# An AdaLN transformer kernel on one core: setup reordered, and the next batch's first scores placed between the down products

## The chip, the core and the metric

The kernel runs on one core of one Trainium2 chip. Its engines are named as in the profile: PE (TensorE, products and transposes), PEld (the weight loads of PE), DVE (VectorE), ACT (ScalarE), POOL (GpSimd) and SP (SyncE, which here only issues DMAs; "SPq"). Products land in PSUM, eight banks of 512 columns; everything else is in SBUF. The metric is the device time of one execution in microseconds (us).

## The reference, cut to what matters

Two layers on x of 4 batches, 512 tokens, 256 features. Layer 0, where the whole change lies:

```python
mod = (silu(c) @ wmod).reshape(4, 6, 1, -1)            # sa, ca, ga, sb, cb, gb
ga = sign(ga) * maximum(abs(ga), 0.25)                  # gb the same
h = layernorm(x) * (1 + ca) + sa
x = x + ga * attention(h)      # 16 heads of 16, causal, ALiBi bias, softmax, @ Wo + bo
h = layernorm(x) * (1 + cb) + sb
x = x + gb * ((silu(h @ wg.T) * (h @ wu.T)) @ wd.T)     # hidden 1024
```

Layer 1 has windowed attention (8 heads of 128) and a mixture of 8 experts with a shared one. It isn't changed but for one semaphore's name and its count.

## The kernel before, in words

Each engine has its own instruction stream, written by hand, and semaphores tie them together. In layer 0 the four batches run one after the other: a_core(b), the attention, then b_all(b), the feed-forward part. What can be done early for batch b+1 stands inside the work of batch b. The first three batches are a hardware loop (Fori).

**Exact scores.** q and k are each split into three bf16 parts: ACT makes part 0 (L577, semaphore a_p1), DVE the remainder (L869), ACT part 1 (L580, a_p2), POOL part 2 (L455, a_p3). There are four such tiles i, q and k of heads 0 to 7, then of heads 8 to 15. SP stacks the parts with 24 small DMAs a batch (`stack`, L322, 12 to each half of the heads) in qst and kst. A head's row maxima are needed before its exponentials: PE computes each head's scores once with the query on the partitions (`max_units`, L1337 with the mask at L1339: four units a head, of 512, 256, 128 and 384 columns), and DVE reduces each unit (`head_maxima`, L888). The maxima of a group of heads are turned by PE (`turn_max`, L1345), split in three parts by ACT, DVE, ACT and POOL (L585, L894, L587, L468) and sent by three DMAs (`max_rows`, L329) in three further rows of qst. Group 0 is heads 0 to 11, group 1 heads 12 to 15. Only then can PE make the scores with the key on the partitions, maximum already subtracted (`km_scores`, L1381 and L1383, eight products a head), which ACT exponentiates (L596). Four heads at a time `pv` (L1356) multiplies by v, DVE copies (L904), PE turns back (`turn`, L1368) and DVE normalises (L912, L914). Scores lie in two sets of three banks, so km_scores(h) waits for the exponential of head h-2; probabilities have eight places.

**Order around a batch's start.** In ffn_up(b) PE puts the 48 units of group 0 of batch b+1 between its products (L1269). ffn_down(b) (L1282, 64 instructions of 256 columns) has one turn_max among them. Then a_core(b+1) starts: km_scores(0) and (1), then heads 2 to 5 with the 16 units of group 1 among them in banks 6 and 7, turn_max, pv(0), and so on in groups: pv(n), two heads, turn(n), two heads. Near its end it turns the next batch's normalised x (xhat_T, L1233), projects q, k and v of b+1 (L1313, L1322), turns ctx, waits for ACT's copy (L605), and multiplies by Wo (L1428). b_all begins when DVE has normalised x again (L791).

**Setup, batch 0.** After the projections PE makes three row products of the modulation (`mod_row_products`, L1306: gates and the layer 1 scale), then the 48 units of group 0 in four banks with two blocks of modulation columns (`mod_columns`, L1293) between them, then turn_max. DVE makes the gate rows (`gate_rows`, L858, L861) after 24 units; SP sends the rows to DRAM (L342) and broadcasts them back (L345); DVE makes gabo, gate times output bias (L955). ACT and POOL split the feed-forward weights in high and low parts (L633, L478) once they are loaded.

## Time and profile before

| what | value |
|---|---|
| median of 3 runs | 1100.68 us (1100.08 to 1103.75) |
| the profiled execution's own time | 1098.13 us |
| its span, first to last instruction | 1096.3 us |
| PE busy | 1012.1 us, 92% |
| DVE busy | 571.6 us, 52% |
| ACT busy | 373.1 us, 34% |
| POOL busy | 175.4 us, 16% |
| mean granted clock of TensorE | 0.978 |

Busy time of PE is an upper bound on its work, since products are pipelined and their recorded durations overlap: what one costs is the distance between the starts of it and the next. The granted clock 1.00 is 2.4 GHz, 0.50 is 1.2 GHz.

### The profile page before, as it was taken

The numbers are of one execution on the slowest core, as the hardware profiler recorded it, in microseconds if no ns is written. First come the engines' busy times: TensorE is split into PE (matmuls) and PEld (weight loads), VectorE is DVE, ScalarE is ACT, GpSimd is POOL, SyncE is SP. The second block draws the span as 40 slices with busy tenths as digits, with TensorE's granted clock in tenths as the row PEclk, the third lists the DMA queues.
The fourth block names the chain that finished last, engine by engine and source line by source line (L and its number), as shares of the span: only waits on it lengthen the run. The fifth ranks groups of instructions, "written<-read, shape, count | busy, mean of one in ns | idle before, by whom it ended". The sixth has DMA issues, their size and how long they took to land.

```text
span 1096.3 us, 15965 instructions
## 1 busy us (share of the span) xinstructions
PE 1012.1 (92%) x5675; PEld 717.2 (65%) x5676; DVE 571.6 (52%) x1253; ACT 373.1 (34%) x675; POOL 175.4 (16%) x155
## 2 busy tenths in 40 slices
PE   6869999999999979898999999989999899999998
PEld 4535675657566647677877787777778656556665
DVE  4654755574477433456646565574566444333333
ACT  2245316512641443345324433543453221111110
POOL 2042100200120000031013002200310004133332
...
GB/s 280 230 115 37 85 3 0 76 39 1 0 115 0 2 18 136 122 43 1 1 1 1 19 0 0 19 0 0 0 135 1 111 369 78 65 86 78 75 80 15
DMA packets 50938, 66.81 MB, mean 61 GB/s; under 512 B 10813, under 2 KB 43454, under 8 KB 50382
## 3 DMA queue, kind: packets, MB, share of 16 engines
...
q8 instruction: 23, 0.38, 0.1%
q14 instruction: 15, 0.12, 0.0%
...
## 4 chain that ended last, share of the span: by engine, by line
PE 72%; DVE 11%; ACT 8%; issue 6%; DMA 1%; POOL 1%; SPq 0%; DVEq 0%; ACTq 0%; POOLq 0%
PE ps L1269 13%; PE ps L1552 9%; PE ps L1282 8%; PE ps L1711 7%; PE ps L1625 5%; PE ps L1728 3%; PE ps L1617 3%; PE ps L1356 3%; PE ps L1337 3%; PE ps L1313 2%; ACT arena L699 2%; PE ps L1381 2%; ACT arena L596 2%; DVE ssq L1013 2%; DVE arena L1022 2%
## 5 line engine op out<-in xcount | busy, mean ns | idle before, releaser
L888 DVE TENSOR_REDUCE small<-ps 128x1 f32<-128x512 f32 (+3 forms) x256 | 116.0, 487 | 45.9 <-PE ps L1339 39.9
L1552 PE MATMUL ps<-arena_parts,gates_bc_parts 128*128 128x512 f32 x384 | 109.2, 406 | 4.3 <-DVE arena L1022 3.7
L596 ACT ACTIVATE arena<-ps 128x1280 f32<-128x1280 f32 x64 | 76.5, 1235 | 69.7 <-PE ps L1383 69.6
L498 POOL TENSOR_TENSOR rnorm<-ssq,minus_half 128x8 f32<-128x8 f32 x32 | 52.7, 1646 | 241.8 <-DVE ssq L1016 241.8
L1552 PEld LDWEIGHTS ps<-arena_parts,gates_bc_parts 128*128 128x128 f32 x384 | 69.0, 188 | 24.2 <-DVE arena L1022 9.3
L1337 PE MATMUL ps<-arena 99*128 99x512 bf16 (+3 forms) x256 | 75.0, 325 | 10.3 <-DVE small L888 9.6
L1711 PE MATMUL ps<-arena,gates_bc 128*128 x184 | 83.0, 593 | 0.9 <-ACT gates_bc L745 0.5
L796 DVE SCALAR_TENSOR_TENSOR utmp<-ps,gates_bc 128x256 f32<-128x256 f32 x48 | 20.3, 422 | 121.7 <-PE ps L1625 72.2
L699 ACT ACTIVATE arena<-ps,nmax 128x192 f32<-128x192 f32 (+1 forms) x128 | 50.3, 404 | 93.0 <-DVE nmax L1000 93.0
L1269 PE MATMUL ps<-arena_parts,gates_bc_parts 128*128 128x512 f32 x240 | 76.9, 412 | 0.0
L1381 PE MATMUL ps<-arena 102*128 102x512 bf16 (+3 forms) x256 | 62.1, 307 | 9.3 <-DMA arena<-arena 5.4
L1617 PE MATMUL ps<-arena 128*128 128x128 f32 x448 | 57.9, 282 | 10.3 <-ACT WA L707 8.9
L1013 DVE TENSOR_REDUCE ssq<-arena 128x8 f32<-128x1024 f32 x32 | 39.0, 1220 | 53.9 <-ACT arena L675 53.3
L1617 PEld LDWEIGHTS ps<-arena 128*128 128x128 f32 x448 | 53.3, 194 | 17.7 <-DVE arena L1054 9.3
L1337 PEld LDWEIGHTS ps<-arena 99*128 99x128 bf16 x256 | 25.9, 102 | 57.0 <-DVE small L888 43.3
L1625 PE MATMUL ps<-arena,WA 128*128 128x256 f32 x256 | 58.3, 381 | 2.9 <-ACT WA L707 2.9
L1552 PE MATMUL ps<-arena_parts,WA_parts 128*128 128x512 f32 x192 | 59.5, 391 | 0.0
L675 ACT ACTIVATE arena<-ps 128x1024 f32<-128x1024 f32 x32 | 32.9, 1028 | 77.7 <-PE ps L1552 77.7
L1538 PE MATMUL ps<-arena,WA 128*128 128x192 f32 (+1 forms) x256 | 56.7, 336 | 1.5 <-ACT arena L668 1.2
L1196 DVE TENSOR_TENSOR arena<-arena,ps 128x512 f32<-128x512 f32 x23 | 15.8, 688 | 78.9 <-ACT arena L741 78.9
L1282 PE MATMUL ps<-WA,arena 128*128 128x256 f32 x256 | 56.4, 380 | 0.0
L1339 PE MATMUL ps<-maskq,identb 128*128 128x128 bf16 x256 | 56.3, 231 | 0.0
...
## 6 DMA issues: line engine op xcount, KB each, us to landing
...
```

Source lines behind the costliest of these rows:

```text
L596: ac.activation(probs[:, h % 8, :], banks(3 * (h % 2), 3)[:, 0:KM], ACT.Exp, scale=float(D0) ** -0.5).then_inc(s["a_exp"], 1)
L699: ac.activation(pr1[:, i % 2, hh, c0:], sc4[:, hh, c0:], ACT.Exp, bias=nmax1[:, i % 2, hh:hh + 1], accum_out=rsum1[:, i % 2, hh:hh + 1]).t ...
L888: v.reduce_max(rowmax[:, NT * h + qt:NT * h + qt + 1], ps[:, banks_of[u % len(banks_of)], 0:(qt + 1) * P], AX_X)\
L1013: v.reduce_sum(ssq[:, u % 2, :], sq[:, u % 2, :].rearrange("p (h d) -> p h d", h=H1), AX_X)\
L1269: last = mm(ps[:, 2 + i + 2 * (f % 3), :], a[:, c, f * P:(f + 1) * P], h[:, c, :], start=(m == 0), stop=(m == n - 1))
L1282: last = mm(ps[:, 6 + t // 2, (t % 2) * E:(t % 2 + 1) * E], gbuf[:, f, t * P:(t + 1) * P], dw[:, f, :], start=(f == 0), stop=(f == nf - 1))
L1337: mm(ps[:, bank, 0:(qt + 1) * P], qst[0:MAX_ROW, h, qt * P:(qt + 1) * P], kst[0:MAX_ROW, h, 0:(qt + 1) * P], start=True, stop=False)
L1381: mm(sc[:, at:at + KM_W[kt]], kst[0:STACK, h, kt * P:(kt + 1) * P], qst[0:STACK, h, kt * P:S], start=True, stop=False)
L1552: last = mm(ps[:, bank + half, :], h[:, c, t * P:(t + 1) * P], w[:, c, col + half * 512:col + half * 512 + 512], start=(i == 0), stop=(i = ...
L1617: last = mm(ps[:, 6, hh * P:(hh + 1) * P], v1[:, t - 1 + k, h * P:(h + 1) * P], pT1[:, w % 2, hh, k, :], start=(k == k0), stop=(k == 1))
L1625: last = mm(ps[:, 7, 0:E], oT1[:, t % 2, h, :], wo1[:, h, :], start=(h == 0), stop=(h == H1 - 1))
L1711: last = mm(ps[:, 1 + 2 * j + half, :], xsT[:, j, c, :], wgu[:, c, bass.ds(e * (2 * FE) + half * FE, FE)], start=(c == 0), stop=(c == KE - 1))
```

## The change

Setup. Each part of a tile is stacked as soon as that part is there, not after part 2. The unit ring starts before the row products, which now stand among the units. ACT copies the raw gate rows out of PSUM; DVE makes gate rows 0 after all 48 units, gate rows 1 after the units of group 1. SP sends the maxima first, then the rows. The group 1 units of batch 0 come before the loop, with km_scores 0 to 3 among and behind them. POOL makes the low parts of the feed-forward weights before the third part of the maxima, and gabo is POOL's now, behind both groups' maxima.

Loop. Between the 32 down products of batch b (m = 0 to 31) PE puts the 16 units of group 1 of b+1 in banks 0 and 1 (m = 0 to 15), turn_max of group 0 (m = 3) and of group 1 (m = 17), both in bank 2, and km_scores of heads 0 to 3 (m = 15, 23, 27, 31). ACT's and DVE's streams follow that order. In the core each pv is in two parts with a head between them; project_qk(b+1, 2) stands before the wait for ACT's copy of ctx. Transposed xhat goes to banks 3 and 4, and probabilities begin at place 4.

```diff
+
+EARLY = 4
+PROBS_AT = [(h + EARLY) % 8 for h in range(H0)]
 WO_BANK = (6, 7, 0, 1)
 F0 = 1024
...
-                    sp.wait_ge(s["a_p3"], 4 * b + i + 1)
-                    for r, part in enumerate(pt):
-                        sp.dma_start(st[r:r + STRIDE * (D0 - 1) + 1:STRIDE, HG * g:HG * g + HG, :], parts[:, i, part, :])\
-                            .then_inc(s[f"a_stack{g}"], 16)
+                    for part in range(3):
+                        sp.wait_ge(s[f"a_p{part + 1}"], 4 * b + i + 1)
+                        for r in range(STRIDE):
+                            if pt[r] == part:
+                                sp.dma_start(st[r:r + STRIDE * (D0 - 1) + 1:STRIDE, HG * g:HG * g + HG, :],
+                                             parts[:, i, part, :]).then_inc(s[f"a_stack{g}"], 16)
...
-            sp.wait_ge(s["rows_sb"], 4)
+            max_rows(0, 0)
+            sp.wait_ge(s["size_ready"], 6)
+            sp.wait_ge(s["rows_sb"], 2)
             for g in range(3):
                 sp.dma_start(mod_rows_d[0:1, 8 * g * E:8 * (g + 1) * E].rearrange("o (b n) -> (o b) n", b=B),
-                             mod_rows[:, g, :]).then_inc(s["rows_kept"], 16)
+                             mod_rows[g]).then_inc(s["rows_kept"], 16)
+            max_rows(0, 1)
             sp.wait_ge(s["rows_kept"], 16 * 3)
             sp.dma_start(gates_flat[:, 0:8 * E], mod_rows_d[0:1, 0:8 * E].to_broadcast([P, 8 * E]))\
                 .then_inc(s["g0_in"], 16)
-            max_rows(0, 0)
...
-                max_rows(b, 1)
                 stack(b + 1)
                 max_rows(b + 1, 0)
-            max_rows(B - 1, 1)
+                max_rows(b + 1, 1)
...
-            third_max_part(0, 0)
-            pool.wait_ge(s["gabo_done"], 1)
-            residual_bias(0, NT)
-
             for i, (raw, high, low) in enumerate(w0_pieces):
                 pool.wait_ge(s["w_high"], i + 1)
                 gp.tensor_tensor(low, raw, high, ALU.subtract).then_inc(s["w_low"], 1)
+            third_max_part(0, 0)
+            third_max_part(0, 1)
+            pool.wait_ge(s["gabo_done"], 1)
+            pool.wait_ge(s["g0_in"], 16)
+            gp.tensor_tensor(gabo, gates_bc[:, 0:8:2, :], bo_bc.unsqueeze(1).to_broadcast([P, B, E]), ALU.mult)\
+                .then_inc(s["gabo_done"], 1)
+            pool.wait_ge(s["gabo_done"], 2)
+            residual_bias(0, NT)
...
-                third_max_part(b, 1)
...
                 third_max_part(b + 1, 0)
-            third_max_part(B - 1, 1)
+                third_max_part(b + 1, 1)
...
-            def a_core(b, more):
-                for h in range(H0):
-                    if h == 6:
-                        max_parts(b, 1)
+            def exps(b, h0, h1):
+                for h in range(h0, h1):
                     act.wait_ge(s["a_s2"], H0 * b + h + 1)
                     if h >= 8:
...
-                    ac.activation(probs[:, h % 8, :], banks(3 * (h % 2), 3)[:, 0:KM], ACT.Exp,
+                    ac.activation(probs[:, PROBS_AT[h], :], score_banks(h)[:, 0:KM], ACT.Exp,
                                   scale=float(D0) ** -0.5).then_inc(s["a_exp"], 1)
+
+            def a_start(b):
+                max_parts(b, 0)
+                exps(b, 0, 1)
+                max_parts(b, 1)
+                exps(b, 1, EARLY)
+
+            def a_core(b, more):
+                exps(b, EARLY, H0)
...
+            act.wait_ge(s["in_wo0"], 32)
+            ac.activation(bo_bc, bo_bc, ACT.Copy, scale=4.0).then_inc(s["gabo_done"], 1)
             for u in range(2):
                 act.wait_ge(s["rows_ps"], u + 1)
                 ac.activation(size[u], ps[0:B, 2 + u, :], ACT.Abs, scale=0.5).then_inc(s["size_ready"], 1)
+                ac.copy(half_sign[u], ps[0:B, 2 + u, :]).then_inc(s["size_ready"], 1)
             act.wait_ge(s["rows_ps"], 3)
...
             max_parts(0, 0)
-            act.wait_ge(s["rows_kept"], 16 * 3)
+            exps(0, 0, EARLY)
+            max_parts(0, 1, 6)
...
-                max_parts(b + 1, 0)
+                a_start(b + 1)
...
+                    if beside_down is not None and t == NT // 2:
+
+                        dve.sem_inc(s[k + "_half"], 1)
+                        beside_down()
...
-                head_maxima(b, 1, (6, 7), 0, 4 * (H0 - MAX_HEADS[1][0]))
-                max_resid(b, 1)
...
+                        dve.wait_ge(s["rows_kept"], 16 * 3)
...
+                dve.wait_ge(s["g0_in"], 16)
...
-            head_maxima(0, 0, (0, 1, 4, 5), 0, 24)
-            for u in range(2):
-                gate_rows(u)
-            head_maxima(0, 0, (0, 1, 4, 5), 24, 40)
+            head_maxima(0, 0, (0, 1, 4, 5), 0, 40)
             dve.wait_ge(s["modT_ps"], 3)
             mod_out(0, 6)
             mod_out(1, 0)
             head_maxima(0, 0, (0, 1, 4, 5), 40, units)
+            gate_rows(0)
             max_resid(0, 0)
-            dve.wait_ge(s["in_wo0"], 32)
-            dve.wait_ge(s["g0_in"], 16)
-            dve.wait_ge(s["rows_sb"], 4)
-            v.scalar_tensor_tensor(out=gabo, in0=gates_bc[:, 0:8:2, :], scalar=4.0,
-                                   in1=bo_bc.unsqueeze(1).to_broadcast([P, B, E]), op0=ALU.mult, op1=ALU.mult)\
-                .then_inc(s["gabo_done"], 1)
-            dve.wait_ge(s["gabo_done"], 1)
+            head_maxima(0, 1, (6, 7), 0, 4 * (H0 - MAX_HEADS[1][0]))
+            gate_rows(1)
+            max_resid(0, 1, 6)
+
+            def last_heads(b):
+                head_maxima(b, 1, (0, 1), 0, 4)
+                max_resid(b, 0)
+                head_maxima(b, 1, (0, 1), 4, 4 * (H0 - MAX_HEADS[1][0]))
...
-                        after_up=lambda: max_resid(b + 1, 0))
+                        after_up=lambda: last_heads(b + 1), beside_down=lambda: max_resid(b + 1, 1))
...
-                    if t % 2 == 1:
-                        last.then_inc(s[k + "_o"], 1)
-                    if t == 0 and after_first is not None:
-                        after_first()
+                        if t % 2 == 1 and f == nf - 1:
+                            last.then_inc(s[k + "_o"], 1)
+                        if beside is not None:
+                            beside(nf * t + f)
...
+                def pv(n, half):
+
+                    if half == 0:
+                        pe.wait_ge(s["a_exp"], H0 * b + 4 * n + 4)
+                        if n >= 1:
+                            pe.wait_ge(s["a_oT"], 4 * b + n)
+                    for kt in ((0,), range(1, NT))[half]:
                         for j in range(4):
...
-                    last.then_inc(s["a_pv"], 1)
+                    if half == 1:
+                        last.then_inc(s["a_pv"], 1)
...
-                        pe.wait_ge(s["a_m2"], 2 * b + 2)
+                        pe.wait_ge(s["b_x"], NT * b + 1)
...
-                km_scores(0)
-                km_scores(1)
...
-                pe.wait_ge(s["b_x"], NT * b + 1)
-                for h in range(2, 6):
-                    km_scores(h, lambda i, h=h: max_units(b, 1, (6, 7), 4 * (h - 2) + i, 4 * (h - 2) + i + 1))
-                turn_max(b, 1)
-                pv(0)
-                km_scores(6)
-                km_scores(7)
-                turn(0)
...
-                km_scores(15)
-                turn(2)
+                for n in range(3):
+                    h = 4 * n + EARLY
+                    if n == 0:
+                        km_scores(b, h)
+                    km_scores(b, h + 1)
+                    if n == 0:
+                        pe.wait_ge(s["b_half"], b + 1)
+                        pe.wait_ge(s["a_m2"], 2 * b + 2)
+                    pv(n, 0)
+                    km_scores(b, h + 2)
+                    pv(n, 1)
+                    km_scores(b, h + 3)
+                    if n < 2:
+                        km_scores(b, h + 4)
+                    turn(n)
                 if more:
                     pe.wait_ge(s["xhat_ready"], NT * (2 * b + 2))
                     pe.wait_ge(s["a_exp"], H0 * b + H0 - 1)
-                    xhat_T(b + 1, 0, xhat, s["a_xT"])
-                pv(3)
+                    xhat_T(b + 1, 0, xhat, s["a_xT"], 3)
+                pv(3, 0)
+                pv(3, 1)
...
+                if more:
+                    project_qk(b + 1, 2)
...
                 if more:
-                    project_qk(b + 1, 2)
                     project_qk(b + 1, 3)
...
-                    ffn_down(b, 8, wdown, gT, "b", lambda: turn_max(b + 1, 0))
+
+                    def next_scores(m):
+
+                        if m < 4 * (H0 - MAX_HEADS[1][0]):
+                            max_units(b + 1, 1, (0, 1), m, m + 1)
+                        if m == 3:
+                            turn_max(b + 1, 0)
+                        if m == 15:
+                            km_scores(b + 1, 0)
+                        if m == 17:
+                            turn_max(b + 1, 1)
+                        if m == 23:
+                            pe.wait_ge(s["a_m2"], 2 * b + 4)
+                        if m in (23, 27, 31):
+                            km_scores(b + 1, (m - 19) // 4)
+
+                    ffn_down(b, 8, wdown, gT, "b", next_scores)
...
+            pe.wait_ge(s["a_r1"], 4)
+            ring = (0, 1, 4, 5)
+            max_units(0, 0, ring, 0, 8)
             pe.wait_ge(s["in_mod1"], 32)
-            pe.wait_ge(s["a_r1"], 2)
             mod_row_products(0)
+            max_units(0, 0, ring, 8, 14)
             mod_row_products(1)
-            pe.wait_ge(s["a_vc"], 1)
+            max_units(0, 0, ring, 14, 20)
+            pe.wait_ge(s["a_vc"], 2)
             mod_row_products(2)
-            pe.wait_ge(s["a_r1"], 4)
-            max_units(0, 0, (0, 1, 4, 5), 0, 8)
-            pe.wait_ge(s["a_vc"], 2)
+            max_units(0, 0, ring, 20, 26)
             mod_columns(0, range(6, 10))
-            max_units(0, 0, (0, 1, 4, 5), 8, 16)
+            max_units(0, 0, ring, 26, 32)
             mod_columns(1, range(4))
-            max_units(0, 0, (0, 1, 4, 5), 16, 4 * MAX_HEADS[0][1])
+            max_units(0, 0, ring, 32, 4 * MAX_HEADS[0][1])
+            pe.wait_ge(s["size_ready"], 6)
             turn_max(0, 0)
-            pe.wait_ge(s["size_ready"], 2)
-            pe.wait_ge(s["signs_done"], 2)
-            pe.wait_ge(s["rows_sb"], 4)
             pe.wait_ge(s["modT_done"], 6)
+            for m in range(4 * (H0 - MAX_HEADS[1][0])):
+                max_units(0, 1, (6, 7), m, m + 1)
+                if m >= 10 and m % 2 == 0:
+                    km_scores(0, m // 2 - 5)
+            km_scores(0, 3)
+            turn_max(0, 1, 6)
+            pe.wait_ge(s["rows_sb"], 2)
             pe.wait_ge(s["in_wo0"], 32)
```

Not shown: km_scores now stands outside a_core with the same eight products; banks, the place of the modulation rows (in xhat and utmp) and the names of some semaphores change with it.

## Rows read from the trace of the kernel before

**Rows 1.** Windows: length; busy PE, PEld, DVE, ACT, POOL; then PEclk, DMA share, GB/s.
```profile
0.00:65.00 65.00, 44.69 (x209) 27.53 (x210) 35.85 (x82) 15.10 (x23) 11.85 (x18) 0.82 0.69 219
...
177.70:277.70 100.00, 95.08 (x636) 61.73 (x635) 58.08 (x138) 37.55 (x48) 9.88 (x9) 1.00 0.12 32
...
36.00:40.00 4.00, 3.72 (x28) 2.78 (x27) 3.07 (x9) 0.00 (x0) 0.00 (x0) 0.75 0.66 174
```

**Rows 2.** Timeline of PE in setup: start, us, line, operation, [idle before <-releaser].
```profile
26.62 5.34 PE L1306 MATMUL ps<-arena,scT 128*4 128x256 f32 x24
32.50 0.38 PE L1337 MATMUL ps<-arena 99*128 99x512 bf16 x1 [0.54 <-DMA arena<-arena]
...
39.33 3.52 PE L1293 MATMUL ps<-scT,arena 128*128 128x4 f32 x16
...
59.20 0.48 PE L1345 MATMUL ps<-ident,small 128*128 128x128 f32 x1 [1.19 <-DVE small L888]
65.08 0.61 PE L1381 MATMUL ps<-arena 102*128 102x512 bf16 x1 [5.41 <-DMA arena<-arena]
...
77.73 1.71 PE L1356 MATMUL ps<-arena 128*32 128x512 f32 x16
```

**Rows 3.** Timeline of SP's DMA issues in setup.
```profile
21.34 16.21 SPq L322 DMA_DIRECT2D arena<-arena  x24
```

**Rows 4.** Timeline of ACT, twice in setup, once in the core of batch 1.
```profile
18.12 0.59 ACT L577 CAST arena<-ps 128x512 bf16<-128x512 f32 x1 [3.53 <-PE ps L1313]
...
49.01 3.88 ACT L633 CAST gates_bc_parts<-WA 128x1024 fp32r<-128x1024 f32 x4 [16.38 <-DMA WA<-in_wdown]
...
181.08 4.74 ACT L596 ACTIVATE arena<-ps 128x1280 f32<-128x1280 f32 x4 [2.28 <-PE ps L1383]
```

**Rows 5.** Timeline of DVE, twice in setup, once at batch 1's start.
```profile
46.63 0.66 DVE L858 TENSOR_SCALAR arena<-ps 4x512 f32<-4x512 f32 x1
...
49.26 6.43 DVE L888 TENSOR_REDUCE small<-ps 128x1 f32<-128x512 f32 x16
...
169.22 8.26 DVE L888 TENSOR_REDUCE small<-ps 128x1 f32<-128x512 f32 x16 [1.16 <-PE ps L1339]
```

**Rows 6.** Timeline of POOL in setup.
```profile
60.70 1.01 POOL L468 TENSOR_TENSOR arena<-arena 48x128 bf16<-48x128 f32 x1 [33.80 <-ACT arena L587]
...
63.97 9.26 POOL L478 TENSOR_TENSOR WA_parts<-WA,gates_bc_parts 128x1024 fp32r<-128x1024 f32 x4
```

**Rows 7.** Timeline of PE from the down products to pv(0) of batch 1.
```profile
152.20 3.67 PE L1282 MATMUL ps<-WA,arena 128*128 128x256 f32 x16
...
166.18 0.38 PE L1381 MATMUL ps<-arena 102*128 102x512 bf16 x1
...
177.80 2.36 PE L1356 MATMUL ps<-arena 128*32 128x512 f32 x32
```

**Rows 8.** Timeline of PE in ffn_up, the two entries behind a unit's mask product.
```profile
138.13 0.48 PE L1269 MATMUL ps<-arena_parts,WA_parts 128*128 128x512 f32 x1
138.45 0.63 PE L1269 MATMUL ps<-arena_parts,gates_bc_parts 128*128 128x512 f32 x2
```

**Rows 9.** Timeline of PE in the core of batch 1, from km_scores(6).
```profile
180.09 0.39 PE L1381 MATMUL ps<-arena 102*128 102x512 bf16 x1
...
180.89 0.38 PE L1381 MATMUL ps<-arena 102*128 102x512 bf16 x1
...
196.69 2.36 PE L1356 MATMUL ps<-arena 128*32 128x512 f32 x32
...
200.81 0.60 PE L1368 MATMUL ps<-ident,arena 128*128 128x128 f32 x4
```

**Rows 10.** Timeline of PE around the Wo products of batch 1.
```profile
204.81 3.72 PE L1428 MATMUL ps<-WA,arena 128*128 128x256 f32 x16 [0.73 <-ACT arena L605]
...
215.26 1.04 PE L1233 MATMUL ps<-ident,xhat 128*128 128x128 f32 x8
```

**Rows 11.** Timeline of DVE: x normalised again for b_all.
```profile
212.78 1.39 DVE L791 TENSOR_SCALAR xhat<-x_all,mean,rstd 128x256 f32 x4 [0.53 <-POOL rstd L435]
```

122 lines of the change are left out of this document (54 added, 68 removed).

## The prediction

> **What bounds the kernel now.** I read the busy shares first, then the windows, then the timelines of PE and of its releasers where PE stood idle. PE is the bound over the loop: in one period of exactly 100 us it is busy 95.1, DVE 58.1, ACT 37.6, at full clock [rows 1]. So what an edit is worth there is what it takes out of PE's stream: idle time, or waiting between dense work. Setup is different: in its 65 us PE is busy 44.7 with a mean granted clock of 0.82 [rows 1], and it ends with a chain of small steps, turn_max at 59.20 to the first km_scores at 65.08 [rows 2].
>
> Three places have something to give. (1) Setup: PE then does heads 0 to 5 and 16 units before batch 0's pv(0) starts at 77.73 [rows 2]. (2) A batch's start: from the down products at 152.20 to pv(0) at 177.80 is 25.6 us [rows 7]. Its end is paced by DVE: 16 reduces take it 8.26 us there, two banks deep [rows 5]. (3) The groups: from pv(0) at 177.80 [rows 7] to pv(3) at 196.69 [rows 9], 18.9 us, in which ACT's exponentials come in bursts.
>
> **Prices.** A head of km_scores costs PE 0.80 us (180.09 to 180.89) [rows 9]. A head of four units streams the same columns, so 0.80 too. The down products take 166.18 - 152.20 = 14.0 us [rows 7], one of the 32 then 0.44. A pv is 180.09 - 177.80 = 2.29 [rows 7, 9]. turn shows 0.60 for four transposes with the pipeline's tail [rows 9]; without the tail I take 0.45. xhat_T has eight, so 0.9.
>
> **A batch's start, three times.** On PE: 14.0 of down products, 16 units 3.2, heads 0 to 3 3.2, two turn_max some 0.2: 20.6 us. Do they wait? DVE: reduces at full supply cost 6.43/16 = 0.40 us [rows 5], while a down product plus its unit takes PE 0.44 + 0.20, so PE is the slower and DVE keeps up, even with the wait at m = 3 for ACT. km_scores(0) at m = 15, some 10.3 us after the start, wants the three rows. turn_max at m = 3 runs at about 2.9, and in setup that chain takes 65.08 - 59.20 = 5.9 us [rows 2]: landed by 8.8, 1.5 us spare. Queued behind it would be all of PE. The second chain starts at m = 17 and has until head 12. The x updates of the first two tiles stand on DVE behind the units and before the second remainder: 4 x 0.42, done well before m = 23. SP has sent its stacks long before. Exponentials 0 to 2 hide beside the down products; exponential 3 does not: km_scores(5) waits for it, some 1.2 us [rows 4] beginning at the end of head 3, of which head 4 covers 0.80, so 0.5 us of stall. Then 20.6 + heads 4 and 5 1.6 + 0.5 = 22.7 against 25.6: 2.9 saved.
>
> What that leaves out is the price of alternating. Behind a unit's 128-column mask product the next large product holds PE 0.32 us (138.13 to 138.45); the two after it show 0.63 together, 0.16 of it the pipeline's tail, so 0.24 each [rows 8]. The difference is 0.08: its weights cannot load under so short a product. Sixteen units and four heads cost 20 x 0.05 to 0.10. I take 1.1: **1.8 us saved a batch, 5.4 in all**, with bounds 0.9 and 2.9 for each.
>
> The Trainium skill ("TensorE: Matmul & The Clock Gate", "Step-by-step: what each phase is for") says that PE pulls a weight load ahead of running products, so that the next weights load while the present ones work; by that alternating would cost nothing and the saving would be 2.9. The rows disagree for a short product before a wide weight load, and I go by them.
>
> **The groups, four times.** From pv(0) to pv(3) PE must do three pv (6.9), ten heads (8.0), three turns (1.35) and xhat_T (0.9): 17.1 us, where 18.9 pass now. The rest is waiting: four exponentials come in one burst of 4.74 [rows 4], and the heads behind a turn wait for two of them. With a head between the parts of pv and two behind it, I followed every wait by hand with 1.2 us an exponential: km_scores(h) finds exponential h-2 done in each place, pv(n) finds exponential 4n+3 done, and ACT has 4.8 us of work in each 6.1. In the last batch there is no xhat_T, but pv(3) waits about as long for exponential 15. Three splits at 0.08 cost 0.25. Saved 18.9 - 17.35 = **1.55 us a batch, 6.2 in all**; bounds 0.8 (half of it remains wait) and 1.8.
>
> **project_qk(2) moved.** It fills the 0.73 us before Wo [rows 10]. But Wo then starts 1.75 - 0.73 = 1.0 us later, and x is normalised from it: now done at 212.78 + 1.39 = 214.17 [rows 11], where PE comes at 215.26 [rows 10], 1.1 us spare. After: x ready 1.0 later, PE there 0.73 sooner. So the cover is used up, and 0.1 us stays: 0.2 for three.
>
> **Setup, once.** Stack DMAs: the first tile's part 0 is there at 18.12 + 0.59 = 18.7 [rows 4], SP began at 21.34 [rows 3]. 24 issues take 16.21, 0.675 each, so SP, not the parts, paces, and everything comes 2.6 us sooner: the first unit at about 29.8 for 32.50 [rows 2]. PE has nothing from 26.6 until then, since the row products stand behind (5.34 us for the three [rows 2]). 48 reduces are 48 x 0.40 = 19.3 us of DVE; the four-bank ring covers 1.6 us of each insertion, so at full clock row products (1.8 each) cost DVE little. The clock won't stay full: it fell between 36 and 40 us [rows 1], behind the first block of columns. At half clock a row product is 3.6 and a column block 3.52 [rows 2], 1.9 lost at each. I allow three such losses and small ones: DVE ends its 48 at 29.8 + 19.3 + 7 = 56 (now 59.1). Then turn_max, ACT, and gate rows 0, which stand on DVE before the remainder (0.66 + 0.68 [rows 5], of which 0.9 is not hidden): remainder at 57.7, ACT's part at 58.1. POOL must by then have made the four low parts, 9.26 us, begun a microsecond behind ACT's high parts, which wait for the last weight DMA at 49.01 [rows 4, 6], some 2.6 sooner here: 47.4 to 56.7. So POOL is not last, but only by 1.4 us; it is the floor. POOL's third part to the first score is 65.08 - 60.70 = 4.4 [rows 2, 6]: rows at 62.5, against 65.08.
>
> The larger gain follows: the group 1 units are done in that wait. DVE, from 57.7, needs 8.3 us for them at its two-bank pace [rows 5], to 66.0; heads 0 to 3 are bound by four exponentials of 1.2 from 63.9, to 68.8; then ACT's and DVE's step for the second turn_max, 0.6. pv(0) at about 70 against 77.7: **7.7 us saved**. gate rows 1, 1.35 us, hide beside the exponentials. Late next is POOL and SP: rows to DRAM, maxima, broadcast (I allow 5 us, an estimate from the 5.9 of the chain above), gabo and the bias, each of the size of a low part and so 2.3 (9.26/4 [rows 6]), then the rstd at about 82, where DVE wants it before the copy of pv(2) near 84. Nearly used up: 2 us more and it stops PE.
>
> **Sum.** 5.4 + 6.2 + 0.2 + 7.7 = 19.5 us. The profiled execution took 1098.13, so 1078.6; it lay 2.55 under the median of the runs, 1100.68. Against that median: 1081.2. Layer 1 and the experts move as a block.
>
> **Rivals.** (A) *The clock eats setup.* All of setup's PE work at half clock: 12 heads x 1.6 + 10.7 + 7.0 = 36.9 from 29.8 is 66.7, 10.7 later than assumed, so pv(0) at 80.7 and setup loses 3.0; the rest gains 11.8. Net 8.8: 1091.9. For it: the new idle time at 26.6 and the thin column products. Against: row products are dense. The same page ("HAM oscillation — how this bites in real kernels") says that waits on DMA send PE back to half clock; it speaks for this rival, and the fall in the row of 36 to 40 us fits. Chance 0.12. (B) *Nothing from the batch starts*: interleaved work stretches them so that they last 25.6 still; 19.5 - 5.4 = 14.1, 1086.6; chance 0.12. (C) *More*: alternating is free (+3.3), groups give 1.8 each (+1.0), the clock holds in setup and only POOL's floor stays (+1.5): 25.3, 1075.4; chance 0.12. (D) *Slower*: the three row DMAs of group 0 land late inside the down products, and PE with everything behind km_scores(0) stands. That must cost 19.5 + 3.3 = 22.8 us in three batches, 7.6 each, past the 1.5 spare: the chain would have to last 15.0 us instead of 5.9. Queues are nearly empty there (DMA share 0.12 [rows 1]). Chance 0.03, and 0.03 for losing just the gain this way.
>
> **Chances and range.** The likeliest, 15 to 24 us saved, has 0.58. Range 1073 to 1092: from C with 2 us to A; it leaves out D and the far ends of C and A, under 0.2. Faster 0.94, same 0.03, slower 0.03; 0.3% is 3.3 us, about what a measurement of this kernel can tell from no change.
>
> **What would show it.** Right: first unit near 29.8; first km_scores at 61 to 64 and pv(0) near 70; down products to pv(0) in 23.8; pv(0) to pv(3) in 17.3; the xhat_T of b_all waiting on DVE's L791 for a moment. Wrong: PEclk 0.50 through 30 to 55; PE idle behind "DMA arena<-arena" between down products; PE idle behind "ACT L596" in the groups; POOL's rstd late in batch 0.

## The result, and the profile after

The changed kernel takes **1091.09 us** (median of 4 runs, 1090.33 to 1092.78) against 1100.38 (4 runs, 1099.92 to 1103.75) measured beside it: ratio 0.9921, 95% interval 0.9904 to 0.9937. That is 9.3 us faster where the forecast was 19.5. The time lies inside the range, and 0.8 us from rival A's figure, but that nearness is luck: rival A had setup 3.0 us slower and the rest 11.8 faster, and the profile has setup 1.3 faster and the rest of layer 0 7.6. The size of the gain is half of what was worked out. The profiled executions differ by less, 1098.13 to 1090.33, spans 1096.3 and 1088.5.

Windows of the changed kernel: setup, the period from pv(0) of batch 1 to pv(0) of batch 2, and pieces of setup (columns as in [rows 1]):
```profile
0.00:65.00 65.00, 47.52 (x222) 27.82 (x224) 35.41 (x85) 16.46 (x26) 17.25 (x20) 0.86 0.74 202
...
173.98:271.51 97.53, 94.98 (x637) 60.75 (x635) 57.84 (x138) 37.45 (x48) 9.91 (x9) 1.00 0.12 33
...
32.00:36.00 4.00, 2.87 (x16) 1.70 (x16) 2.14 (x5) 0.00 (x0) 0.00 (x0) 0.50 1.15 214
...
64.00:68.00 4.00, 3.42 (x17) 1.17 (x16) 3.36 (x8) 0.00 (x0) 0.00 (x0) 0.50 0.05 9
```
Before, pv(0) of batch 2 starts here, and that of batch 1 at 177.80 [rows 7]:
```profile
277.70 2.36 PE L1356 MATMUL ps<-arena 128*32 128x512 f32 x32
```
A period is 97.53 us against 277.70 - 177.80 = 99.90; the "exactly 100 us" of the prediction is the length of the window in [rows 1], which opens 0.1 us early. PE is busy for the same 95 us in both. So 2.4 us of idle time went per batch. Setup is where the forecast expected most, and there PE still runs at half clock in several places.

Timeline of PE in setup, changed kernel:
```profile
14.14 10.08 PE L1341 MATMUL ps<-hT,WA 128*128 128x512 f32 x16 [0.96 <-ACT hT L563]
33.13 0.59 PE L1365 MATMUL ps<-arena 99*128 99x512 bf16 x1 [5.46 <-DMA arena<-arena]
36.21 2.35 PE L1334 MATMUL ps<-arena,scT 128*4 128x256 f32 x8
...
50.35 3.06 PE L1321 MATMUL ps<-scT,arena 128*128 128x4 f32 x16
...
60.89 0.30 PE L1373 MATMUL ps<-ident,small 128*128 128x128 f32 x1 [1.29 <-DVE small L916]
...
73.63 0.28 PE L1373 MATMUL ps<-ident,small 128*128 128x128 f32 x1
74.77 0.39 PE L1385 MATMUL ps<-arena 102*128 102x512 bf16 x1 [0.86 <-DVE xhat L888]
76.44 1.06 PE L1400 MATMUL ps<-arena 128*32 128x512 f32 x8
```
The first unit starts at 33.13, not at 29.8: it was at 32.50 before [rows 2]. PE now stands idle for 5.46 us ahead of it, waiting for the stack. The first turn_max is 1.7 us later than before [rows 2], the second at 73.63, and pv(0) comes at 76.44 for 77.73: 1.3 us saved, where 7.7 were forecast.

SP's issue of the stack DMAs, and the line of the DMA view for issues between 18 and 35 us (count, KB each, median us to landing), changed kernel:
```profile
18.54 15.66 SPq L330 DMA_DIRECT2D arena<-arena  x24
```
```profile
arena<-arena SPq DMA_DIRECT2D x24, 128.0 KB, 5.7
```
SP does begin 2.8 us sooner than in [rows 3]. But a piece now needs 5.7 us to land. In the kernel before the same view gives 2.8 for these 24, and over the whole program the median for such a piece is 2.4.

Timeline of PE from the down products to pv(1), changed kernel, against [rows 7, 9]:
```profile
150.16 0.65 PE L1310 MATMUL ps<-WA,arena 128*128 128x256 f32 x2
150.65 0.38 PE L1365 MATMUL ps<-arena 99*128 99x512 bf16 x1
...
173.09 0.39 PE L1385 MATMUL ps<-arena 102*128 102x512 bf16 x1 [0.54 <-ACT arena L604]
...
173.98 1.06 PE L1400 MATMUL ps<-arena 128*32 128x512 f32 x8
174.97 0.39 PE L1385 MATMUL ps<-arena 102*128 102x512 bf16 x1
...
175.86 1.50 PE L1400 MATMUL ps<-arena 128*32 128x384 f32 x24
...
178.88 0.60 PE L1413 MATMUL ps<-ident,arena 128*128 128x128 f32 x4
179.59 0.39 PE L1385 MATMUL ps<-arena 102*128 102x512 bf16 x1
...
180.47 1.07 PE L1400 MATMUL ps<-arena 128*32 128x512 f32 x8
...
192.63 2.36 PE L1400 MATMUL ps<-arena 128*32 128x512 f32 x32
```
The batch's start is 173.98 - 150.16 = 23.82 us, with the 0.5 us stall of km_scores(5) where the forecast put it. The groups are not as forecast: pv(0) to pv(1) is 6.49 us, and pv(0) to pv(3) 192.63 - 173.98 = 18.65, against 18.89 before. Behind a turn the next head starts 0.71 us later (178.88 to 179.59), not 0.45.

ScalarE in the same stretch shows why:
```profile
175.97 1.24 ACT L604 ACTIVATE arena<-ps 128x1280 f32<-128x1280 f32 x1 [0.65 <-PE ps L1387]
178.29 3.52 ACT L604 ACTIVATE arena<-ps 128x1280 f32<-128x1280 f32 x3 [1.09 <-PE ps L1387]
```
The score behind the turn, head 9, may overwrite its banks when exponential 7 is done. The products of head 8 start at 178.09, and there a sum of starts lets head 7 end; its last product started at 178.03 and its recorded end is 178.25. Exponential 7 starts at 178.29, so 0.2 us later than in the sum, and ends 1.24 us later, at 179.5. Head 9 starts there.

PE and DVE at the end of layer 0's attention, against [rows 10, 11]:
```profile
201.58 3.62 PE L1451 MATMUL ps<-WA,arena 128*128 128x256 f32 x16
210.79 1.09 PE L1261 MATMUL ps<-ident,xhat 128*128 128x128 f32 x8 [0.43 <-DVE xhat L813]
```
```profile
209.35 1.38 DVE L813 TENSOR_SCALAR xhat<-x_all,mean,rstd 128x256 f32 x4 [0.53 <-POOL rstd L444]
```
The 0.73 us before Wo is gone, and 0.43 of it comes back as a wait for the normalised x.

### The profile page after: what moved, and what is told of

Read it like the earlier page. It is cut to its first block, busy times and chain, and to the rows that moved or that the text cites. A ratio compares the mean times of both kernels' runs of the same rounds, so it can differ in the third digit from the quotient of the medians.

```text
span 1088.5 us, 15982 instructions
## 1 busy us (share of the span) xinstructions
PE 1015.4 (93%) x5675; PEld 713.7 (66%) x5676; DVE 568.8 (52%) x1252; ACT 374.2 (34%) x678; POOL 177.4 (16%) x156
## 4 chain that ended last, share of the span: by engine, by line
PE 75%; DVE 12%; ACT 7%; issue 3%; DMA 1%; POOL 0%; DVEq 0%; SPq 0%; ACTq 0%; POOLq 0%
PE ps L1297 13%; PE ps L1597 9%; PE ps L1310 8%; PE ps L1756 7%; PE ps L1670 5%; PE ps L1400 4%; PE ps L1773 4%; PE ps L1662 3%; PE ps L1365 3%; PE ps L1385 3%; ACT arena L721 2%; PE ps L1341 2%; DVE ssq L1041 2%; DVE arena L1050 2%; PE ps L1610 2%
## 5 line engine op out<-in xcount | busy, mean ns | idle before, releaser
L1597 PEld LDWEIGHTS ps<-arena_parts,gates_bc_parts 128*128 128x128 f32 x384 | 69.2, 189 | 24.5 <-DVE arena L1050 9.3
L1310 PE MATMUL ps<-WA,arena 128*128 128x256 f32 x256 | 67.5, 390 | 0.0
L1385 PE MATMUL ps<-arena 102*128 102x512 bf16 (+3 forms) x256 | 57.5, 306 | 3.3 <-ACT arena L604 1.6
L1224 DVE TENSOR_TENSOR arena<-arena,ps 128x512 f32<-128x512 f32 x23 | 15.8, 688 | 78.9 <-ACT arena L763 78.9
```

The lines of the kernel that those rows point to most:

```text
L1310: last = mm(ps[:, 6 + t // 2, (t % 2) * E:(t % 2 + 1) * E], gbuf[:, f, t * P:(t + 1) * P], dw[:, f, :], start=(f == 0), stop=(f == nf - 1))
L1385: mm(sc[:, at:at + KM_W[kt]], kst[0:STACK, h, kt * P:(kt + 1) * P], qst[0:STACK, h, kt * P:S], start=True, stop=False)
L1597: last = mm(ps[:, bank + half, :], h[:, c, t * P:(t + 1) * P], w[:, c, col + half * 512:col + half * 512 + 512], start=(i == 0), stop=(i = ...
```

## Experiments

Each kernel below is the changed kernel with the edit shown; the diffs show the main lines, "..." marks what is left out, and the streams of the other engines follow the same order. The kernel before ran beside them in four groups: 1100.61 us (7 runs), 1099.39 (14), 1099.55 (9) and 1100.19 (9). Each ratio is to that, with its 95% interval. The changed kernel did not run beside them; its own ratio is 0.9921 (0.9904 to 0.9937). Most intervals below overlap that one, and there the times don't tell the edit from the changed kernel: the traces do. Clear of it are late loads and the three kernels that combine edits, below it, and heads 0 to 3 behind the last down product, above it.

**Row products ahead of the units.**
```diff
...
+            mod_row_products(0)
+            mod_row_products(1)
...
+            mod_row_products(2)
...
             max_units(0, 0, ring, 0, 8)
-            mod_row_products(0)
             max_units(0, 0, ring, 8, 14)
...
```


> The changed kernel with one part of setup undone: the three row products stand before the first unit again, right behind the projections, and the 48 units follow with only the two column blocks among them. Theory 1 (setup lost its gain because PE stands idle for 5.5 us before the first unit while the row products wait behind it, and then cut DVE's reduces three times, 1.85 + 0.89 + 1.10 us): PE is busy up to the first unit, DVE ends its 48 units about 4 us sooner (56.5 instead of 60.7), and pv(0) of batch 0 starts near 72.5 instead of 76.4; about 1087 us in the median. Rival (setup is set by POOL's low parts, which end at 58.8, and the chain behind them): the end of the 48 units moves, pv(0) stays within 1 us of 76.4; about 1090.5.


Measured: 1089.19 us (1088.9 to 1091.79), 0.9907 [0.9891, 0.9924]. The first unit comes at 32.48 with 0.33 us of idle time, no later than with an idle PE, and pv(0) at 74.37, 2.07 sooner.
```profile
26.81 5.34 PE L1334 MATMUL ps<-arena,scT 128*4 128x256 f32 x24
32.48 0.38 PE L1365 MATMUL ps<-arena 99*128 99x512 bf16 x1 [0.33 <-DMA arena<-arena]
```
The row products fill the time in which the stack lands, as they did before the change. Of the 2.07 us, 0.65 is the place of the first unit, which varies by more than that from profile to profile (see below); 1.4 lies behind it, so that is what the row products and the clock cost between the units. It is half of what theory 1 had (the 48 units ended 2.5 us sooner, not 4), and the clock is a reason: 1.00 instead of 0.50 in 32 to 36 us, but 0.50 instead of 0.70 in 48 to 64. The idle time in front is thus not the only thing that sends it down.

**The stack in whole tiles**, as in the kernel before, with everything else as changed.
```diff
-                    for part in range(3):
-                        sp.wait_ge(s[f"a_p{part + 1}"], 4 * b + i + 1)
+                    sp.wait_ge(s["a_p3"], 4 * b + i + 1)
...
```


> The changed kernel with the stacks as they were: SP waits for part 2 of a tile before it sends its six DMAs. Theory 1 (the first unit waits for the last of twelve DMAs, and these queue behind 1.5 MB of x and the second modulation matrix, so an early issue brought next to nothing): first unit within 0.7 us of 33.1, pv(0) of batch 0 within 1 us of 76.4, about 1091.5 us. Rival (the early issue did bring the 2.6 us of the prediction, and a slower projection at half clock ate them): first unit near 35.5, pv(0) near 79, about 1093.5.


Measured: 1090.22 us (1089.01 to 1092.81), 0.9915 [0.9896, 0.9933]. SP starts at 21.14 and not at 18.54, and the first unit is at 32.55, pv(0) at 75.85. A piece lands in 3.0 us, not 5.7. Issuing 2.6 us earlier bought nothing.

**The loads of x for batches 1 to 3 behind the weight loads** in SP's queue.
```diff
-            for b in range(1, B):
-                sp.dma_start(x_all[:, b * NT * E:(b + 1) * NT * E].rearrange("p (t e) -> p t e", e=E),
-                             x_rows[:, b]).then_inc(s["in_x"], 16)
...
             sp.dma_start(wdown, chunks(wdown_d)).then_inc(s["in_ffn"], 16)
+            for b in range(1, B):
+                sp.dma_start(x_all[:, b * NT * E:(b + 1) * NT * E].rearrange("p (t e) -> p t e", e=E),
+                             x_rows[:, b]).then_inc(s["in_x"], 16)
```


> The changed kernel with the loads of x of batches 1 to 3 (1.5 MB) issued behind the stacks and the feed-forward weights, not before the stacks. Theory 1 (the stack DMAs are late because the loads fill the queues): their time to landing falls from 5.7 us towards the 2.4 us of the loop, the first unit starts at 29.5 to 31 instead of 33.1, and pv(0) of batch 0 moves 1.5 to 2.5 us forward; about 1088.5 us. Rival (SP's own 0.65 us an issue and the last part of tile 1 set it): first unit at 32.5 or later, about 1090.5.


Measured: 1087.56 us (1085.54 to 1087.98), 0.9879 [0.9862, 0.9895]. pv(0) at 73.45. Timeline of PE, and the DMA line for issues between 18 and 36 us:
```profile
28.70 0.38 PE L1365 MATMUL ps<-arena 99*128 99x512 bf16 x1 [1.70 <-DMA arena<-arena]
...
55.43 0.30 PE L1373 MATMUL ps<-ident,small 128*128 128x128 f32 x1 [1.29 <-DVE small L916]
58.77 0.29 PE L1365 MATMUL ps<-arena 99*128 99x128 bf16 x1 [2.24 <-DVE small L916]
```
```profile
arena<-arena SPq DMA_DIRECT2D x24, 128.0 KB, 2.4
```
With 1.5 MB of loads out of the way a piece lands in 2.4 us instead of 5.7, and the first unit starts at 28.70, 1.1 us sooner than even the forecast had it. The Trainium skill ("DMA: Bandwidth & Descriptors", "Queues, rings and completion order") says that on each DMA engine the descriptors of a ring are consumed in ring order; the two landing times agree. They would also fit a bandwidth that all transfers share: the edit takes away both at once.

By that the setup should have gained 4.4 us, and it gained 3.0. Up to the first turn_max it is 5.5 us ahead (55.43 for 60.89), and 2.5 are lost again behind it, 1.6 of them on DVE, shown here with POOL beside it:
```profile
55.21 2.00 DVE L885 TENSOR_SCALAR arena<-arena 4x512 f32<-4x512 f32 x1
57.24 0.68 DVE L888 SCALAR_TENSOR_TENSOR xhat<-arena 4x512 f32<-4x512 f32 x1
```
```profile
47.66 9.27 POOL L481 TENSOR_TENSOR WA_parts<-WA,gates_bc_parts 128x1024 fp32r<-128x1024 f32 x4 [20.46 <-ACT gates_bc_parts L654]
```
The first operation of the gate row takes 2.00 us while POOL makes low parts, to 56.93, and ends 0.28 us behind them. In the changed kernel the same operation comes at 60.67, when POOL is idle, and takes 0.40. So coming earlier it was held up until POOL had finished. The other 0.9 us lie in the units and scores behind it, which run at half clock until 69.2 us.

**The turn behind all four heads of a group.**
```diff
-                    km_scores(b, h + 1)
-                    if n == 0:
+                        km_scores(b, h + 1)
...
                     pv(n, 0)
                     km_scores(b, h + 2)
+                    km_scores(b, h + 3)
                     pv(n, 1)
-                    km_scores(b, h + 3)
                     if n < 2:
                         km_scores(b, h + 4)
+                        km_scores(b, h + 5)
                     turn(n)
```


> The changed kernel with another order in the core: first part of pv, two heads, second part, two heads, turn (instead of a head between the parts and turn before the last head). Nothing is left out. Theory 1 (a group takes 6.49 us, not 6.05, since head h+5 still waits 0.26 us for the exponential of head h+3, which starts only 0.2 us behind its products' last start, and the rest is 0.17 us of switching between full and 32-column weights that the sum lacked): the wait between turn and the next head is gone and a group takes 6.2 to 6.3 us, 0.2 to 0.3 less twice a batch in four batches; about 1089 us. Rival (PE is simply dense here, turn costs 0.7 us): a group takes 6.45 to 6.55, about 1091.


Measured: 1090.01 us (1089.02 to 1090.66), 0.9904 [0.9888, 0.9921]. Groups 0 and 1 take 6.23 and 6.22 us instead of 6.49: the 0.26 went with the wait. Group 2 takes 6.45 instead of 5.66, because its turn now comes right behind pv and waits 0.81 us for the copy. In sum 18.90, nothing gained.

**That order in groups 0 and 1, the changed kernel's in group 2.**
```diff
...
                     km_scores(b, h + 2)
-                    pv(n, 1)
-                    km_scores(b, h + 3)
+                    if n == 2:
+                        pv(n, 1)
+                        km_scores(b, h + 3)
+                    else:
+                        km_scores(b, h + 3)
+                        pv(n, 1)
+                        km_scores(b, h + 4)
+                        km_scores(b, h + 5)
                     turn(n)
```


> The changed kernel with another order of TensorE's work in the first-layer attention core: in groups n = 0 and 1 it is probs x values a, two key-major scores, probs x values b, two scores, turn; group n = 2 keeps the changed kernel's order. Wait theory (the score behind the turn waited 0.26 us for an exp in every group, and the turn in group 2 needs a score ahead of it to hide the copy): groups 6.23, 6.23 and 5.66 us, pv(0) to pv(3) 18.1 us against 18.65, 0.5 us a batch, 2 us in all, 1089 us. Rival (the sum of the work sets the core, an order only shifts the wait): pv(0) to pv(3) stays at 18.6 to 18.9 us and the time at 1091.


Measured: 1089.0 us (1087.17 to 1090.83), 0.9914 [0.9892, 0.9937]. The four cores take 18.11, 18.11, 18.11 and 18.05 us. PE, batch 1:
```profile
175.03 1.06 PE L1400 MATMUL ps<-arena 128*32 128x512 f32 x8
...
181.26 1.06 PE L1400 MATMUL ps<-arena 128*32 128x512 f32 x8
187.48 1.06 PE L1400 MATMUL ps<-arena 128*32 128x512 f32 x8
...
193.14 2.14 PE L1400 MATMUL ps<-arena 128*32 128x512 f32 x24
```
The wait theory holds, 0.54 us a batch. The ratio alone would not show it. In this profile the first unit came at 33.85 behind 6.62 us of waiting, and pv(0) of batch 0 at 78.06. The kernels that keep the changed kernel's loads and setup vary there: in six others the first unit was at 32.25 to 34.42.

**Three edits together**: late loads, that order, and no wait of PE for the second gate row ahead of the loop.
```diff
...
             turn_max(0, 1, 6)
-            pe.wait_ge(s["rows_sb"], 2)
```


> Three edits on the changed kernel together: the loads of x for batches 1 to 3 issued behind all weight loads, the order of the core as in the run above, and TensorE no longer waiting for the second gate row before the batch loop. If the gains add (3.0 from the loads, 2.0 from the order, 0.5 to 0.9 from the wait): pv(0) of batch 0 at 72.6 us, time 1085 us. Rival (the gate row is on the path elsewhere: its transfer feeds the gates, and the third max parts wait for it on GpSimd): the wait comes back in batch 0, and the time is 1086 to 1087.


Measured: 1084.51 us (1083.03 to 1084.89), 0.9871 [0.9853, 0.989]; pv(0) of batch 0 at 72.73. The gains add: pv(0) is within 0.2 us of the 72.6 expected, and the ratio is 0.0050 below the changed kernel's, 5.5 us, for a sum of 5.5 to 5.9. PE at 0.50 of the clock between 56 and 64 us is left:
```profile
56.00:64.00 8.00, 4.91 (x22) 1.64 (x22) 6.83 (x14) 1.58 (x2) 1.13 (x2) 0.50 0.03 7
64.00:72.00 8.00, 7.71 (x51) 4.97 (x49) 3.46 (x8) 4.96 (x5) 0.00 (x0) 0.68 0.00 0
```

**The first product of setup units 26 to 47 computed twice**, to keep PE busier there.
```diff
...
+                    for again in range(1 + twice):
                         mm(ps[:, bank, 0:(qt + 1) * P], qst[0:MAX_ROW, h, qt * P:(qt + 1) * P],
-                           kst[0:MAX_ROW, h, 0:(qt + 1) * P], start=True, stop=False)
+                           kst[0:MAX_ROW, h, 0:(qt + 1) * P], start=True, stop=again < twice)
...
-            max_units(0, 0, ring, 26, 32)
+            max_units(0, 0, ring, 26, 32, 1)
...
```


> The changed kernel with the first product of the first layer's setup units 26 to 47 computed twice (same result), so that TensorE is busier where VectorE's reduces pace it (48 to 61 us). Clock theory (TensorE idles behind the reduces, its granted clock falls to 0.50 there, and units 48 to 63 and the first key-major scores then run at half clock, 11.5 us instead of 8.3): the units still end near 60.8 us, the granted clock stays 1.00 in 56 to 72 us, the 16 units of the second group take 8.3 to 9.5 us, pv(0) of batch 0 comes 2 to 3 us earlier, 1088 to 1089 us. Rival 1 (reduces and exps pace these units whatever the clock): clock 1.00, but 11 to 11.5 us, time 1091. Rival 2 (the added work only costs): 22 x 0.2 us at half clock, pv(0) up to 4 us later, 1093 to 1095.


Measured: 1093.08 us (1091.61 to 1098.03, 10 runs), 0.9953 [0.9937, 0.997]; pv(0) at 75.93.
```profile
48.00:64.00 16.00, 13.07 (x107) 8.71 (x107) 13.50 (x37) 5.73 (x7) 9.71 (x5) 1.00 0.01 2
64.00:72.00 8.00, 7.53 (x43) 4.48 (x44) 4.42 (x11) 2.46 (x2) 0.00 (x0) 0.57 0.02 3
```
The clock stayed at 1.00 to 64 us (0.70 in the changed kernel), but it fell right behind, and from the first turn_max to the second it took 12.5 us, against 12.7. The first five units of the group took 3 us at full clock: they waited for DVE. So no theory held whole: the repeats held the clock while they lasted, and not behind them, and the group's first part is not set by the clock. pv(0) gained 0.5, and 1.1 counted from the first unit, which came 0.6 us later here; all of it before the first turn_max. That the time is 2 us longer has its place in the profile behind 859 us, where the experts begin and the two profiles are still within 0.1 us of each other; this edit doesn't explain it.

**Heads 0 to 3 behind the last down product**, the units still between them.
```diff
-                        if m == 15:
-                            km_scores(b + 1, 0)
...
-                        if m in (23, 27, 31):
-                            km_scores(b + 1, (m - 19) // 4)
+                        if m == 31:
+                            for h in range(EARLY):
+                                km_scores(b + 1, h)
...
```
PE's wait for the maxima moves to m = 31 with them, and ACT makes all four exponentials behind the parts of the second maxima.


> The changed kernel with the four key-major scores all behind the last down product instead of between the down products; the 16 units stay between them. Exp theory (what the interleaved scores bring is that the exps of heads 0 to 3, 1.24 us each on ScalarE, run beside the down products): down products end 1.95 us earlier, then scores and exps alternate, pv(0) 25.6 us behind the first down product against 23.82, that is 1.8 us in each of three batches, 1096 to 1097 us. Rival (TensorE's own work sets the stretch, the exps fit in wherever the scores stand): 23.8 us and 1091.


Measured: 1093.64 us (1092.92 to 1094.65), 0.9958 [0.9943, 0.9972]; down products to pv(0) 149.47 to 174.23. That is 24.76, 0.94 more than in the changed kernel and 0.84 less than before. ACT:
```profile
168.64 6.94 ACT L604 ACTIVATE arena<-ps 128x1280 f32<-128x1280 f32 x6 [3.90 <-PE ps L1386]
```
Six exponentials in one run now pace PE. The mechanism is the expected one, at half its price: the down products ended 2.47 us sooner, not 1.95 (18.18 us behind their start, for 20.65), and in one run an exponential takes 6.94/6 = 1.16 us, not 1.24. Alternating costs the four scores next to nothing: with them between the down products all this work takes 21.44 us (150.16 to 171.60), 3.26 more than the 18.18 without them, and four heads are 3.2. So about half of the batch start's 1.78 us comes from interleaved scores, half from interleaved units.

**Both gate rows behind the second group's reduces**, no PE wait for them.
```diff
-            gate_rows(0)
             max_resid(0, 0)
             head_maxima(0, 1, (6, 7), 0, 4 * (H0 - MAX_HEADS[1][0]))
-            gate_rows(1)
             max_resid(0, 1, 6)
+            gate_rows(0)
+            gate_rows(1)
...
-            pe.wait_ge(s["rows_sb"], 2)
```


> The changed kernel with both gate rows computed behind the reduces of the second unit group and both remainders (instead of the first row between the two groups and the second ahead of the second remainder), and TensorE no longer waiting for the second gate row. VectorE theory (the 16 units of the second group start behind 1.08 us of gate row on VectorE, and pv(0) behind 0.86 us of the second): the reduces of the second group start 1.1 us earlier, pv(0) of batch 0 at 74.5 us, 1089 us. Rival (TensorE at half clock sets these units, 11.5 us long, whenever VectorE comes to them): the units end at most 0.3 us earlier, only the 0.86 us goes, pv(0) at 75.3 to 75.6 us, 1090 us. Both leave the setup before it alone, which moved pv(0) between 75.8 and 78.1 us in the profiles of kernels with this setup; so the distance from the end of unit 47 to pv(0) is what counts: 15.7 us in the changed kernel, 13.7 by the first theory, 14.6 to 14.8 by the rival.


Measured: 1092.29 us (1091.45 to 1092.65), 0.9925 [0.99, 0.995]. Both expectations fell. From the first turn_max to pv(0) it took 15.8 us (changed kernel: 15.6), with PE at half clock all through 56 to 72 us. The reduces of the second group start 1.0 us behind the first turn_max (61.51 to 62.53), as in the changed kernel (60.89 to 61.92): where the gate row stood, DVE now waits 0.92 us for ACT's part of the maxima. The row had filled a gap. And batch 0's core became 1.1 us longer: PE's turn there waited 1.06 us for DVE.

**Four banks for the first ten units of the second group.**
```diff
-                max_units(0, 1, (6, 7), m, m + 1)
+                max_units(0, 1, (6, 7, 0, 1) if m < 10 else (6, 7), m, m + 1)
...
```


> The changed kernel with four banks instead of two for the first ten units of the second group in the setup. Ring theory (TensorE waits there for a bank behind each reduce, 2 to 3 us in all, and that idle time brings its clock down for the rest of the group): the first ten units issue without waits, granted clock above 0.54 in 64 to 72 us, from unit 47's end to pv(0) 13.5 us instead of 15.7, 1089 us. Rival (the reduces are the pace of the first units, and TensorE's clock is down from the 48 units before): 15.2 to 15.7 us, 1091 us.


Measured: 1090.91 us (1090.43 to 1091.39), 0.9914 [0.989, 0.9939]. Turn_max to pv(0) is 14.6 us, 0.9 less, in between the two expectations: no unit waits until 67.1, yet the clock is 0.50 through 64 to 72 us all the same.

**Everything so far in one kernel**: late loads, the core's order, no PE wait for the row, four banks, and on DVE:
```diff
...
-            gate_rows(0)
             max_resid(0, 0)
-            head_maxima(0, 1, (6, 7), 0, 4 * (H0 - MAX_HEADS[1][0]))
+            head_maxima(0, 1, (6, 7, 0, 1), 0, 10)
+            head_maxima(0, 1, (6, 7), 10, 16)
-            gate_rows(1)
             max_resid(0, 1, 6)
+            gate_rows(0)
+            gate_rows(1)
```


> Everything that gained or is expected to: loads of x behind the weight loads, the order of the core with groups of 6.23, 6.23 and 5.66 us, no wait for the second gate row, gate rows behind the second group's reduces, four banks for the first ten units of the second group. With the three edits of the earlier run pv(0) of batch 0 was at 72.73 us and the time 1084.51. If the slow gate row (2.1 us beside GpSimd's low parts) was on the path: pv(0) at 70 to 70.5 us, 1082 us. Rival (half clock sets the second group): pv(0) at 72 us or later, 1084.


Measured: 1084.19 us (1081.26 to 1085.25), 0.9848 [0.9824, 0.9872]. pv(0) of batch 0 comes at 67.15, sooner than either expectation had it and 5.6 us sooner than with three edits, with PE mostly at full clock:
```profile
56.00:64.00 8.00, 6.89 (x55) 4.10 (x54) 6.17 (x15) 4.19 (x5) 0.92 (x2) 0.85 0.02 5
64.00:72.00 8.00, 7.55 (x77) 3.85 (x75) 3.37 (x7) 7.18 (x8) 0.93 (x1) 1.00 0.02 4
```
But the time is that of three edits, and pv(0) of batch 1 comes only 0.4 sooner (169.66 for 170.05). PE, POOL and DVE in batch 0's core:
```profile
87.67 0.66 PE L1414 MATMUL ps<-ident,arena 128*128 128x128 f32 x4 [3.45 <-DVE arena L931]
```
```profile
79.81 2.37 POOL L486 TENSOR_TENSOR arena<-gates_bc,arena 128x1024 f32<-128x1024 f32 x1 [11.83 <-DMA gates_bc<-mod_rows_kept]
82.26 2.36 POOL L469 TENSOR_TENSOR x_all<-x_all,arena 128x1024 f32<-128x1024 f32 x1
84.58 1.02 POOL L444 TENSOR_TENSOR rstd<-vareps,minus_half 128x4 f32<-128x4 f32 x1
```
```profile
85.64 1.38 DVE L813 TENSOR_SCALAR xhat<-x_all,mean,rstd 128x256 f32 x4 [4.87 <-POOL rstd L444]
86.94 0.68 DVE L931 COPY arena<-ps 128x512 f32<-128x512 f32 x1
```
Read upwards: the turn waits for the copy, the copy stands on DVE behind the normalising, that waits for the rstd, and the rstd stands on POOL behind gabo and the bias, which wait for the gates to come back from DRAM. This is the chain that the prediction named as late next, "2 us more and it stops PE".

**The gate rows in the two gaps of DVE**, behind the 11th and the 15th reduce of the group; else the same kernel.
```diff
             head_maxima(0, 1, (6, 7), 10, 11)
+            gate_rows(0)
             head_maxima(0, 1, (6, 7), 11, 15)
+            gate_rows(1)
             head_maxima(0, 1, (6, 7), 15, 16)
             max_resid(0, 1, 6)
-            gate_rows(0)
-            gate_rows(1)
```


> The kernel of the run with everything together, but with the two gate rows where VectorE waited for TensorE in the second group: the first row behind the 11th reduce (VectorE idle 1.07 us there), the second behind the 15th (0.69 us idle), and so 4 us sooner than at the end. Gate chain theory (rows to DRAM, broadcast, gabo 2.37 us, residual bias 2.36 us and rstd 1.02 us on GpSimd put TensorE's turn in group 2 of batch 0 back by 3.45 us): pv(0) of batch 0 at 67.2 to 68.2 us, the core of batch 0 takes 18.1 to 18.7 us, pv(0) of batch 1 at 164.5 to 166 us against 169.66, time 1080 us. Rival (the core of batch 0 waits for something else, or the rows cost on VectorE's path what they save behind it): pv(0) of batch 1 at 168 to 170 us, 1083 to 1084 us.


Measured: **1081.53 us** (1077.94 to 1082.15), 0.9824 [0.9801, 0.9846]. pv(0) of batch 0 at 67.74, of batch 1 at 165.07; POOL and the window:
```profile
75.11 2.36 POOL L486 TENSOR_TENSOR arena<-gates_bc,arena 128x1024 f32<-128x1024 f32 x1 [7.05 <-DMA gates_bc<-mod_rows_kept]
```
```profile
56.00:64.00 8.00, 6.72 (x50) 3.89 (x49) 7.45 (x19) 3.65 (x4) 1.55 (x2) 0.81 0.03 7
64.00:72.00 8.00, 7.66 (x81) 4.01 (x78) 1.71 (x4) 7.63 (x9) 0.42 (x1) 1.00 0.14 27
```
The gates are back 4.7 us sooner, and PE's wait of 3.45 us is gone. The gate chain theory holds. pv(0) of batch 1 is 4.6 us sooner than in the run before, of which the medians show 2.7: behind layer 0 this profile is 1.5 us longer, which isn't explained. This kernel beats both: 18.7 us under the kernel before, with setup costing 10 us less than there.

## Why the prediction was half right

**A batch's start: right.** Forecast 23.8 us and 1.8 saved; 23.82 and 1.78. That it fits to 0.02 is luck: two small errors cancel. Alternating cost 0.84 us where 1.1 was taken (21.44 us up to head 4, for 20.6 without it), nearly all of it for the units: a down product behind a unit holds PE 0.49 us (150.16 to 150.65) instead of 0.44. Heads 4 and 5 with the stall took 2.38 for 2.1. The rule of the Trainium skill that the prediction quotes ("TensorE: Matmul & The Clock Gate", "Step-by-step: what each phase is for"), that the next weights load beside running products, would have given 2.9 saved; the trace disagrees with it for these short products. Rival B, nothing from here, is out.

**project_qk(2): a little better.** 0.41 us a batch saved, forecast 0.07. From pv(3) to the xhat_T of b_all it is 18.16 us against 18.57. Counted from pv(3), Wo begins 8.95 us behind it for 8.12 before: 0.83 later, where 1.0 was forecast. The normalised x is ready 18.10 us behind it for 17.48, 0.62 later. So the cover was used up as forecast, but by less.

**The groups: the step failed.** "I followed every wait by hand with 1.2 us an exponential: km_scores(h) finds exponential h-2 done in each place". It doesn't, behind a turn. The hand count left out the 0.2 us by which an exponential starts behind the place where a sum of starts ends the head. That is 0.26 us in groups 0 and 1, and the order that avoids it gave it back (0.54 a batch). The larger part is the prices of the sum, above all the term for the splits: 0.25 us for three. With pure stream times the stretch is 17.1 us, and the order without the waits takes 18.1, 1.0 more. Redone from that order's trace, 0.67 of it is the splits: the two parts of a pv show 1.00 and 1.44 us where the whole was 2.29, and the head ahead of the second part 0.87 to 0.89 instead of 0.80. The rest is terms that were too low already: the turns take 0.54, 0.54 and 0.49 instead of 0.45, xhat_T 0.96 instead of 0.9, and the last head ahead of group 2's turn 0.89. A head ahead of a pv took 0.89 already in the kernel before (183.50 to 184.39). So a head that is followed by products of 32 columns of weights costs 0.07 to 0.09 us more than one followed by another head. Saved: 0.24 us a batch for 1.55, even below the lower bound of 0.8.

**Setup: the step failed, twice.** First: "SP, not the parts, paces, and everything comes 2.6 us sooner". SP's issues did come sooner. But the forecast took landing time as fixed, and the stack went out while loads ahead of it were still running: 5.7 us a piece. The first unit came at 33.13 for 29.8. With whole tiles the first unit is as early as with parts, and with the loads of x out of the way it is at 28.70. Nothing in the rows read before said how far the load queue reached; the DMA view, where a piece took 2.8 us when issued 2.8 us later, and the DMA share of the slices, would have given warning. The idle time in front, with the row products moved behind it, then cost clock as rival A had it, 0.50 in 32 to 36 us; with the products in front again 1.4 us of setup came back.

Second, the units of group 1: 8.3 us forecast, 11.5 measured (61.92 to 73.39), with PE at half clock. Rival A's mechanism took that part of the gain: between the two turn_max it is 12.7 us here and 9.8 with everything together, where PE is mostly at full clock. What sends the clock down there is shown only in part: PE at full clock until 64 didn't save it, nor did four banks alone, late loads alone, or the gate rows at the end alone; late loads, four banks and the gate rows out of the way together kept it at 0.85 and then 1.00 (rows at the end), or 0.81 and 1.00 (rows in DVE's gaps). Which of these suffice was not tried, and the cause stays open. The gate row between the groups, for which 0.9 us was taken, costs nothing in the changed kernel, where DVE would wait for ACT, and 1.6 us when POOL works beside it; with the row moved to the end instead, the chain to the gates stops PE.

**The sum.** Saved per batch 1.78 + 0.24 + 0.41 = 2.43, and the periods show 2.4. Three of these are 7.3, the last core 0.3, setup 1.3: 8.9 at the last pv(3) of layer 0, as in the traces (396.57 to 387.64). Behind it the changed kernel is 1.1 us slower in the profile, 700.9 us for 699.7. That part varies between 700.5 and 703.2 us in the profiles of the kernels with the change, but all thirteen are above the one profile of the kernel before, so that the change costs something there is not ruled out. So of the 19.5, setup missed 6.4 and the groups 5.2, and project_qk(2) gave 1.0 more.
